# Products of the identity and a weight table on TensorE, in the product-key prologue and around the first expert

**Profiler page.** How to read it: one execution, slowest core, us unless ns; L and a number is a source line. 1 busy time by engine, 2 the same in 40 slices (tenths; PEclk the granted TensorE clock), 3 DMA queues, 4 the chain that set the end, 5 groups by cost and what they waited for, 6 DMA issues and landing times. The chain is left out here.

```text
span 1849.9 us, 46054 instructions
## 1 busy us (share of the span) xinstructions
PE 1682.0 (91%) x17752; PEld 1399.6 (76%) x17752; DVE 1412.0 (76%) x5153; ACT 514.6 (28%) x897; POOL 138.2 (7%) x182
## 2 busy tenths in 40 slices
PE   3999997679999999999999999999976999998476
PEld 2888886468888888888888788888865788787354
DVE  5677775858888888888888788888864788888533
ACT  1444442521231122123212211321200444343121
POOL 2000000000000000000000000000002111131324
PEclk7999997789999999999999999999978999999789
DMA  8111113750000000000000000000003122231131
GB/s 278 58 49 51 51 46 117 75 43 2 19 20 2 19 19 17 5 19 19 3 19 19 20 2 19 19 2 13 13 13 76 44 77 82 71 111 46 54 111 57
DMA packets 67247, 82.37 MB, mean 45 GB/s; under 512 B 16204, under 2 KB 58902, under 8 KB 66535
## 3 DMA queue, kind: packets, MB, share of 16 engines
q1 hardware_dynamic: 55174, 58.53, 12.4%
q0 software_dynamic: 7712, 16.88, 3.1%
q10 hardware_dynamic: 4160, 4.19, 0.7%
HBM read 59.32 MB, written 25.30 MB: 46 GB/s over the span
## 5 line engine op out<-in xcount | busy, mean ns | idle before, releaser
L907 PE MATMUL pe_ps_o<-pe_up,pb_hid 128*128 128x256 f32 x2048 | 450.1, 381 | 1.4 <-DVE pb_hid L1149 1.4
L907 PEld LDWEIGHTS pe_ps_o<-pe_up,pb_hid 128*128 128x128 f32 x2048 | 388.5, 191 | 53.3 <-DVE pb_hid L1149 1.6
L989 ACT ACTIVATE pb_hid<-pe_ps_h,pe_back 128x512 f32<-128x512 f32 x256 | 175.8, 687 | 431.1 <-PE pe_ps_h L884 431.1
L884 PE MATMUL pe_ps_h<-pe_x_hi,pe_down_hi 128*128 128x256 f16 x1024 | 282.4, 276 | 4.0 <-issue 2.9
L884 PE MATMUL pe_ps_h<-pe_x_hi,pe_down_lo 128*128 128x256 f16 x1024 | 281.1, 275 | 4.3 <-issue 4.3
L884 PE MATMUL pe_ps_h<-pe_x_lo,pe_down_hi 128*128 128x256 f16 x1024 | 281.3, 275 | 0.0
L1149 DVE TENSOR_TENSOR pb_hid<-pb_hid,pe_ps_w 128x512 f32<-128x512 f32 x256 | 164.5, 684 | 109.3 <-PE pe_ps_w L897 108.8
L386 PEld LDWEIGHTS a_ps_v<-a_vals_bd,a_pT 128*128 128x128 f32 x1280 | 185.7, 191 | 31.1 <-issue 2.2
L386 PE MATMUL a_ps_v<-a_vals_bd,a_pT 128*128 128x136 f32 (+1 forms) x1280 | 190.7, 280 | 0.3 <-ACT a_pT L462 0.2
L897 PEld LDWEIGHTS pe_ps_w<-pe_cols,pe_rows 64*128 64x128 f16 x8192 | 131.8, 97 | 72.3 <-issue 72.3
L362 PE MATMUL a_ps_s<-a_keys_bd,a_qT 128*128 128x308 f32 (+1 forms) x512 | 176.9, 428 | 3.4 <-DVE a_pr L589 2.9
(11 more groups left out here) (217 smaller groups left out, 2250.0 us busy)
## 6 DMA issues: line engine op xcount, KB each, us to landing
slots_d<-in_blank SPq DMA_DIRECT2D x1, 4160.0 KB, 64.9
re_taken<-slots_d SPq DMA_DIRECT2D x8, 520.0 KB, 7.2
a_x_all<-in_x ACTq DMA_DIRECT2D x4, 1024.0 KB, 14.7
a_xr<-in_x SPq DMA_DIRECT2D x32, 128.0 KB, 2.1
a_xa<-in_x POOLq DMA_DIRECT2D x32, 128.0 KB, 2.3
pb_hid<-in_down SPq DMA_DIRECT2D x1, 4096.0 KB, 18.7
x<-a_xo SPq DMA_DIRECT2D x32, 128.0 KB, 1.7
pe_x<-x SPq DMA_DIRECT2D x16, 256.0 KB, 2.9
```

What stands on the lines that cost most here:

```text
L884: last = pe.matmul(ps_h[:, g % 2, j, :], w_part[:, c, f, :], x_part[:, p, c, :], start=(c == 0 and n == 0), stop=(c == DC - 1 and n == 2))
L907: last = pe.matmul(ps_o[:, q, :], hid[:, p, f, q * P:(q + 1) * P], up[:, f, :], start=(f == 0), stop=(f == NF - 1))
L989: act.activation(hid[:, p, 2 * g:2 * g + 2, :], ps_h[:, g % 2], ACT.Gelu, scale=back[:, 0:1]).then_inc(hid_ready, 1)
```

**Timings so far.**

| | us |
|---|---|
| median of 3 runs | 1852.47 |
| lowest, highest | 1846.5, 1852.76 |
| the profiled execution | 1851.54 |
| its span in the trace | 1849.9 |
| PE busy | 1682.0 (91%) |
| DVE busy | 1412.0 (76%) |
| ACT busy | 514.6 (28%) |
| POOL busy | 138.2 (7%) |

**Reference program.**

```python
x = x + xattn(layernorm(x), ctx)                       # layer 0, 16 heads
xn = rmsnorm(layernorm(x), norm_w)                     # layer 0, product-key experts
q = (xn @ w_q.T).reshape(b, t, 8, 2, 128)
sim1, sim2 = q[..., 0, :] . keys[:, :, 0], q[..., 1, :] . keys[:, :, 1]   # 64 keys a side
# the 8 best of each side, the 8 best of their 64 sums: fs, fi
hidden = gelu(xn . expert_down[fi]) * relu(fs)
x = x + hidden . expert_up[fi]
x = x + xattn_rope_mask(layernorm(x), ctx, mask)       # layer 1
idx = argmax(softmax(layernorm(x) @ Wr + br))          # layer 1, 8 experts, 512 slots each
out = x + gate * (relu(expert_in @ W1 + b1) @ W2 + b2)
```

**Change tried.** A helper multiplies the identity (the stationary operand) by 256 columns of a float32 weight table and writes one PSUM bank, `count` times, with no wait and no semaphore. It is called at five places in TensorE's program: at the end of the first attention (12), behind the folds of the prologue (36), behind the product that spreads the largest magnitudes (24), at the end of the second attention (74) and before the transposes of the first routed expert (22).

```diff
+def idle_products(pe, bank, weights, data, count):
+    for _ in range(count):
+        pe.matmul(bank, weights, data, start=True, stop=True)
...
             if route:
                 pe.wait_ge(res_done, TILES)
                 route.tally(pe, LAST_BATCH, ps_w).then_inc(route.counted, 1)
+            idle_products(pe, ps_t[:, 0, 0:2, :].rearrange("p a b -> p (a b)"), ident[:], wo[:, 0, 0:D], 74 if route else 12)
...
                 last.then_inc(fold_ready, 1)
             pe.wait_ge(consts, 16 * 4)
+            idle_products(pe, ps_h[:, 0, 0, :], ident[:], wq[:, 0, 0:D], 36)
...
             pe.wait_ge(limit, 5)
             pe.matmul(ps_o[:, 1, 0:2], one_row[:], most[:], start=True, stop=True).then_inc(most_ready, 1)
+            idle_products(pe, ps_h[:, 0, 0, :], ident[:], wq[:, 0, 0:D], 24)
             pe.wait_ge(x_split, 1)
...
+            idle_products(pe, ps_h[:, 0, 0:D], ident[:], w1[:, 0, 0, :], 22)
             transposes(0)
```

**Forecast.** The prediction put TensorE's half-clock folds on the path, with VectorE waiting for them. From 1852.5 us it took 5.5 for the folds and a net 1.3 at the experts: 1845.7; it predicted 1845.5, range 1839 to 1851.

**After the run.** The edit cost 1.4% of the run time.

The change made the kernel slower: 1876.51 us in the median (4 runs, 1876.41 to 1882.29) against 1851.87 us before (4 runs), a ratio of 1.0142 with a 95% interval of 1.0116 to 1.0168. The span of the profiled execution went from 1849.9 to 1874.7 us.

What follows compares the result with a forecast made beforehand.

Steps and rivals of the forecast that it cites:

- the price of a product: All added products: each takes about 0.22 us at the full clock (half of 3.60/8) and 0.45 at half clock.
- the prediction's end near 1760: Second attention's end: 74 products from 1741.0 end near 1760, barrier released about 1757.9; TensorE holds it about 1.5 us.
- Twelve products take 2.7 us and fit the idle 2.85: Prologue's start: twelve products at about 0.22 us take 2.7 us and fit TensorE's idle 2.85 us before the folds.
- The 36 and 24 further products end before TensorE's next input arrives: Prologue behind the folds: both groups end before TensorE's next input; nothing counted for the similarity products they speed up.
- At most 7.1 us from the folds, about 5.5 expected: Prologue folds: full clock makes each 3.5 us, saving at most 7.1; 3.5 expected from the first, about 2 from the second.
- The doubt whether 64-column products hold the clock: Prologue folds: their 64-column products never raised the clock in 15 us, so probably don't hold it; second saves about 2.
- The gain lasts: Behind the prologue: TensorE and VectorE work rigidly, so the 5.5 us gained at the folds stays.
- 2.8 us in the first expert: First routed expert: transposes and first layer fall from 1.94 and 5.62 us to about 1.0 and 3.60; 2.8 us gained.
- The stated way to a loss: Clock drops in folds, 74 overrun barrier by 5 us, blank-slot DMA stalls issue 3 more: about 1858; slower given 0.04.

**Why the prediction was wrong.**

The prediction was 1845.5 us with a range of 1839 to 1851, a gain of 6; measured was a loss of 24.6.

**The main cause** is the group of 74 products at the end of the second attention. They run as 148 TensorE instructions of 34.75 us, and all engines wait at the block's barrier for them: from the last count of the routing to the loads of the slots it took 35.4 us instead of 17.5. With these 74 alone the kernel took 1875.39 us against 1854.55, and its trace shows 18.3 us at that place; with all groups but the 74 the place was back at 17.5 us. The other four groups are not free either: without the 74 the kernel still took 1867.04 us, in a wide spread (1857.48 to 1874.01). The two losses, 20.8 and 12.5 us, add up to more than the 24.6 of the whole change. In part that is the 22 products before the first expert, which start at the half clock when the 74 don't stand ahead of them and then take 12.4 us for 9.7; the rest is not explained.

**The step that failed is the price of a product.** The prediction had put one product at 0.22 us at the full clock and 0.45 at the half one, by halving 3.60/8 of a row of the experts' first layer. That row counts 8 instructions, and the code writes 4 products there: a float32 product runs as two instructions, and 256 columns cost 0.43 us at the full clock and twice that at the half one. The profile before had said so (x8 for two times two written products). Its float32 transposes of 128x128 run as one instruction each: the first expert's row counts 8, and the code writes 8. With the right price the sum of the prediction's own steps turns: 74 products from 1741.0, 14 instructions at 0.43 us and 134 at 0.215, need 34.8 us and end 18 us behind a barrier that opened at 1757.9. (At its own price the prediction's end near 1760 would be 2.1 us behind that barrier and not the 1.5 that it counted.)

**"Twelve products take 2.7 us and fit the idle 2.85"**, those at the end of the first attention, failed by the same factor. They ran at the full clock and took 5.34 us; from the attention's last products to the first fold it was 6.6 us instead of 4.0, so they held that barrier for 2.6 us.

**"The 36 and 24 further products end before TensorE's next input arrives"** fell with it. These stand in the prologue of the product-key block, behind the folds of the keys into the query weights. The 36 last 17.0 us and hold the first transposes until 328.7 us, when their input had been ready since 320.4. The 24 last 10.6 us and hold the first similarity products until 341.3, when theirs was ready at 336.7. VectorE's reduction behind the folds had come 4.4 us earlier; the first products with the down table came 3.8 us later (348.28 for 344.51) and the first selection 1.5 us later.

**"At most 7.1 us from the folds, about 5.5 expected"** had the right mechanism and was a little large. In the change they took 3.76 and 5.89 us instead of 7.06 and 7.09, 4.5 us less. The doubt whether 64-column products hold the clock was right: it stayed at 1.00 through the first fold and was back at 0.50 in the course of the second. **"The gain lasts"** held as far as the times can tell: with six products (12 instructions, 2.75 us) at the end of the first attention alone the kernel took 1850.01 us, 0.9983 of before (0.9974 to 0.9991), about 3 us for a reduction 3.1 us earlier. The Trainium skill, TensorE: Matmul & The Clock Gate, section "What's actually happening", says that the default state of the clock is throttled and activity releases it; by that rule, the trace agrees for the 74 products (a mean of 0.55 in the 6 us from 1746 and 1.00 in the next 6), but the folds before the change left the clock at 0.50 from 303 to 316 us with TensorE busy for 11.7 of the 13.

**"2.8 us in the first expert"** was exact as far as it goes: transposes and first layer took 1.04 and 3.70 us for 1.94 and 5.62. But the 22 products that hold the clock up run for 9.7 us and start the transposes 9.8 us behind the slot loads, where it was 5.3. Together that stretch lost 1.7 us.

**The stated way to a loss** was that the 74 overrun the barrier by 5 us and the added instructions stall issue for another 3, 1858 us in all. It named the right place, but the overrun was 18 us, and the 3 us of stalls are not found: TensorE waited 9.2 us for issue between 336 and 440 us after the change and 9.6 before.

**Would the right number of products have done it?** Half of each group, whose times are those that the prediction had in mind, took 1860.51 us, 1.003 of before (1.0017 to 1.0042): still slower. Up to the first selection it was 5.6 us ahead (3.5 of them from the prologue), the barrier cost 2.1 and the first expert gave 2.7 back, as reckoned. But from the first selection to the end of the product-key block it took 13.4 us more, 6.3 of them in the first pair of tiles and 7.5 in the loop over the others. The first pair runs while a DMA write of blank rows to `slots_d`, issued ahead of SyncE's loop, fills the DMA engines (0.97 busy from 340 to 380 us), and the pair's length varies by as much in kernels with the same code up to there (see what stays open). In the loop TensorE waited for its next instruction up to 1.6 us in each of five turns. These waits appear in both kernels with half of each group and in none of the other six, with the blank write at its old place or moved into the loop. The loop's own code is the same in all; what differs is where it stands in TensorE's program. The two kernels with the waits moved 16 packets of the queue that the profile calls instruction in each of these turns, the other six 15, and one packet of 16 KB was in flight between 3 and 2 us before each wait ended. So one more fetch of instructions a turn goes with the waits; that the position of the loop causes it was not tried. The Trainium skill, Runtime: NRT & Kernel Launch, section "Instruction fetch mechanics", says that a taken branch whose target has left the instruction window makes the sequencer fetch it by DMA first; a wait and a further packet once per turn of the loop fit that.

**What stays open:** 3.6 us of the loss lie in the first pair of the product-key block, where TensorE waits for issue during the blank write. That pair took from 71.8 to 79.9 us in kernels with the write at its old place, 79.9 of it in one whose code up to there is that of before, so neither these 3.6 us nor the 6.3 with half of each group can be put down to the products. That kernel, the one with the 74 alone, also reached the routing's last count 5.9 us later than before, and its fastest run, 1874.03 us, is above the 1872.9 that the 18.3 us at the barrier would make of 1854.55.

**What to carry to other kernels.**

Take the price of an operation from a row of the same type and divide by the number that the code writes, not by the count of the row: here one float32 product is two instructions. Filler work that keeps the clock up must end before the next thing that its engine owes the others, a barrier among them, at the clock with which it starts, which may be the half one; its gain is bounded by the short stretch that it speeds up (here 2.8 and 3.1 to 4.5 us), its overrun by nothing. The one filler that made the whole kernel faster was the one that fitted an idle time of 2.85 us.

**What the hardware showed that was not expected.**

- The write of 4160 KB of blank rows to `slots_d`, 65 us long, goes with waits of engines that need none of its data. At its old place, ahead of SyncE's loop over the pairs, TensorE waited 9.6 us for issue during it, and with the write moved away it waited for none there. Before each of the three waits ended, a packet of the queue that the profile calls instruction was in flight between 3 and 2 us earlier; that its instructions arrive late behind the write fits this and isn't shown. Moved into the loop (1880.26 us for 1855.6) the write held back the next pair's load on the same queue: it landed 66.2 us after its issue, VectorE waited 40.07 us for the rows, and all engines stood still for 20.
- TensorE's drain at a barrier took 1.0 to 1.2 us before and 4.0 us behind the 24 and the 148 added instructions. It ended with the last of them (300.85 and 1780.9), so it is queued work and no cost of its own.
